# Two packed loads of constants, and weights loaded in order of use inside the first chunk, in a macaron layer with an SSD scan

**Profiler page.** The page is one execution under the profiler, slowest core; times in us unless marked ns, Lnnn a source line. Parts: engine busy times, 40 slices in busy tenths (PEclk is TensorE's granted clock), DMA queues, the critical chain, the costliest instruction groups (busy, mean ns, idle before and its releaser), DMA issues.

```text
span 2944.6 us, 54310 instructions; the slowest of 8 cores (2932.2 to 2944.6 us)
## 1 busy us (share of the span) xinstructions
PE 2723.7 (92%) x16264; PEld 1413.1 (48%) x16264; DVE 1993.0 (68%) x3475; ACT 1555.5 (53%) x2814; POOL 394.2 (13%) x850
## 2 busy tenths in 40 slices
PE   1689999999999999989999999999787999999998
PEld 1344554545455454545555454555444444444444
DVE  2447677777767777776867777686556766666664
ACT  1456566565656656555666656566453433443441
POOL 2002121111212111111212111121211000000000
PEclk9899999999999999999999999999888999999999
DMA  9834444443444344344444434443854545445531
GB/s 154 126 99 112 125 119 110 118 112 112 112 126 116 108 123 112 112 101 116 105 125 123 114 101 121 116 105 110 178 152 145 177 153 201 154 155 192 172 110 77
DMA packets 244480, 375.22 MB, mean 127 GB/s; under 512 B 143388, under 2 KB 176228, under 8 KB 234340
## 3 DMA queue, kind: packets, MB, share of 16 engines
q1 hardware_dynamic: 227956, 267.12, 30.7%
q0 software_dynamic: 16240, 104.63, 16.0%
HBM read 224.68 MB, written 155.19 MB: 129 GB/s over the span
## 4 chain that ended last, share of the span: by engine, by line
PE 87%; DMA 4%; DVE 4%; issue 3%; ACT 2%; SPq 0%; DVEq 0%; ACTq 0%
PE pb L676 27%; PE pb L714 15%; PE pb L728 15%; PE pb L701 15%; PE pb L737 3%; PE pb L808 3%; DMA sp_z<-zst 3%; PE pb L812 2%; PE pb L687 2%; PE pb L826 2%; DVE acc L1118 1%; DMA halfc<-half 1%; PE pb L768 1%; PE pb L764 1%; PE pb L789 1%
## 5 line engine op out<-in xcount | busy, mean ns | idle before, releaser
L1118 DVE SCALAR_TENSOR_TENSOR acc<-xp,cwc,acc 128x512 f32<-128x512 bf16 x768 | 571.3, 751 | 165.9 <-ACT acc L903 100.0
L676 PE MATMUL pb<-uF,wz 128*128 128x512 bf16 x2048 | 486.6, 381 | 29.2 <-ACT zst L923 29.1
L676 PE MATMUL pb<-uF,wx 128*128 128x512 bf16 x2048 | 480.4, 382 | 1.5 <-ACT uF L887 1.5
L714 PE MATMUL pb<-wf,uF 128*128 128x512 bf16 x2048 | 467.9, 381 | 3.6 <-ACT uF L887 3.6
L701 PE MATMUL pb<-xc,wr 128*128 128x512 bf16 x2048 | 463.3, 381 | 7.3 <-DMA wr<-sp_wbc 7.3
L887 ACT ACTIVATE uF<-pb 128x1024 bf16<-128x1024 bf16 x192 | 185.2, 1017 | 295.2 <-PE pb L737 294.4
L676 PEld LDWEIGHTS pb<-uF,wz 128*128 128x128 bf16 x2048 | 198.2, 98 | 259.7 <-issue 36.6
L676 PEld LDWEIGHTS pb<-uF,wx 128*128 128x128 bf16 x2048 | 201.5, 98 | 246.7 <-issue 8.4
L701 PEld LDWEIGHTS pb<-xc,wr 128*128 128x128 bf16 x2048 | 198.0, 98 | 233.7 <-issue 12.3
L714 PEld LDWEIGHTS pb<-wf,uF 128*128 128x128 bf16 x2048 | 195.3, 98 | 219.7 <-issue 8.5
L728 PE MATMUL pb<-wz,xc 128*128 128x512 bf16 x1024 | 227.3, 382 | 5.6 <-DVE xc L1301 5.6
(11 more groups left out here) (139 smaller groups left out, 3233.8 us busy)
## 6 DMA issues: line engine op xcount, KB each, us to landing
wr<-sp_wbc SPq DMA_DIRECT2D x125, 512.0 KB, 3.6
sp_xc<-xc SPq DMA_DIRECT2D x64, 512.0 KB, 4.1
sp_z<-zst SPq DMA_DIRECT2D x128, 256.0 KB, 3.0
sp_y<-xc SPq DMA_DIRECT2D x64, 512.0 KB, 5.2
xb<-x POOLq DMA_DIRECT2D x16, 1024.0 KB, 14.0
sp_x<-xb SPq DMA_DIRECT2D x16, 1024.0 KB, 4.0
wx<-sp_y POOLq DMA_DIRECT2D x8, 2048.0 KB, 10.7
wx<-sp_z POOLq DMA_DIRECT2D x8, 2048.0 KB, 12.4
```

Source lines behind the costliest of these rows:

```text
L676: mm = e.matmul(pb[:], w_[:, lo:lo + 128], uF[:, k * CH:(k + 1) * CH], start=(k == 0), stop=(k == KD - 1))
L714: mm = e.matmul(pb[:], uF[:, k * CH + tt * 128:k * CH + (tt + 1) * 128], wf[:, k * D + nh * 512:k * D + (nh + 1) * 512], start=(k == 0), s ...
L1118: e.scalar_tensor_tensor(out=acc[ot % 2][:], in0=xp[:, lo + k:lo + k + CH], scalar=cw[:, ot * 4 + k:ot * 4 + k + 1], in1=acc[ot % 2][:], o ...
```

**Starting point.**

- median of 3 runs: 2945.64 us (2945.45 to 2947.96)
- span of the profiled execution, slowest core: 2944.6 us
- spans of the 8 cores: 2932.2 to 2944.6 us
- mean granted TensorE clock, slowest core: 0.975
- busy: TensorE, VectorE, ScalarE, GpSimd: 2723.7, 1993.0, 1555.5, 394.2 us
- chain that ended last: TensorE 87%, DMA 4%, VectorE 4%

**Computes.**

```python
def layernorm(x):                      # over the last axis, eps 1e-5, no weights
    return (x - mean(x)) / sqrt(var(x) + 1e-5)
def ffn(x, weight):
    return einsum('bsi,oi->bso', x, sign(weight))
def attn(u):                           # INNER 2048, HEADS 8, HEAD_DIM 256, STATE 64
    x, z = u @ Wx.T, u @ Wz.T
    x = silu(causal_conv4(x, conv_w) + conv_b)
    b, c = x @ Wb.T, x @ Wc.T          # per head, 64 states
    dt = softplus(x @ Wdt.T + b_dt);  a = -exp(log_a)
    # per time step and head: state = exp(dt*a)*state + (dt*b) x^T;  y = c . state
    y = ssd_scan(x, b, c, dt, a) + d_param * x
    yn = (y - mean) / sqrt(var + 1e-5) * gn_w + gn_b   # mean, var per batch and head
    return (yn * silu(z)) @ Wout.T
x = x + 0.5 * ffn(layernorm(x), weight)          # x is [16, 4096, 1024] f32
x = x + attn(layernorm(x))
x = x + 0.5 * ffn(layernorm(x), weight)
```

**Change tried.**

- The 13 small constants, each a DRAM tensor and a load of its own on SyncE's queue, are packed by the host into one f32 tensor (164 columns) and one bf16 tensor (776 columns), and loaded in two DMAs. The programs read slices of these two tiles.
- The first x chunk is loaded in four pieces with a semaphore each, so that L1 of a piece waits for its own piece.
- At the start only x, wf, and the blocks 0 and 1 of wx and wz are issued, the latter after GpSimd's memsets. Blocks 2 and 3, wdt and the first three ring pieces are issued from GpSimd's walk through the steps, behind x groups 0 to 9 of chunk 0 (WLOAD).
- The load of the second chunk's x is issued behind x group 11 instead of 5, and its L1 steps move from the x groups of chunk 0 into its tail, behind the first b group.
- The two DRAM-to-DRAM copies are gone. In chunk 0 all eight ring pieces are loaded straight from f32 with a cast, and each is stored to sp_wbc from the ring ("wst"); the load that refills a slot waits for that store. From chunk 1 on the ring reads sp_wbc as before.

```diff
-        if kind == "x" and m == 0 and ot == 5:
+        if kind == "x" and m == 0 and ot in WLOAD:
+            out += [("wl", k) for k in WLOAD[ot]]
+        if kind == "x" and m == 0 and ot == 11:
             out.append(("x0", 1))
-        if kind == "x" and m + 1 < NM:
-            when = (9, 11, 13, 15) if m == 0 else (4, 7, 10, 13)
+        if kind == "x" and 0 < m < NM - 1:
+            when = (4, 7, 10, 13)
             if ot in when:
                 out.append(("L1", m + 1, when.index(ot)))
...
+WLOAD = {0: ("wx2",), 1: ("wz2",), 3: ("wx3",), 5: ("wz3",), 7: ("wdt", "wr0"),
+         8: ("wr1",), 9: ("wr2",)}
+
+
 def tail_steps(m):
     nxt = m + 1 < NM
     sq = [("sq", m - 1, h) for h in range(HEADS)] if m > 0 else []
@@ -115,16 +122,27 @@
     out = []
     if m > 0:
         out += [("yst", m - 1, j) for j in range(4)]
-    if nxt:
+    if nxt and m > 0:
         out += [("R1", m + 1), ("N1", m + 1, 0), ("N1", m + 1, 1)]
+    if m == 0:
+        out += [("wst", w_) for w_ in range(NRING)]
     out += [("dt", m), ("c1", m), ("b", m, 0)] + gate[0]
+    if m == 0:
+        out += [("wst", 3)] + [("L1", 1, tt) for tt in range(NT)]
+        out += [("R1", 1), ("N1", 1, 0), ("N1", 1, 1)]
...
+    if m == 0:
+        out.append(("wst", 4))
...
+    if m == 0:
+        out.append(("wst", 5))
     out += [("b", m, 3), ("es", m, 2), ("es", m, 3)] + sq[2:4] + [("ct", m)] + gate[3]
+    if m == 0:
+        out.append(("wst", 6))
...
+    if m == 0:
+        out.append(("wst", 7))
...
+def _places(widths):
+
+    out, lo = {}, 0
+    for name, n in widths:
+        out[name] = (lo, n)
+        lo += n
+    return out, lo
+
+
+KF_AT, KF = _places((("conv_w", KI * KCONV), ("conv_b", KI), ("gn_w", KI), ("gn_b", KI),
+                     ("d_param", HEADS), ("half", 2), ("b_dt", 1), ("log_a", 1),
+                     ("identf", 40)))
+KB_AT, KB = _places((("ident", 128), ("negr", 128), ("sel", HEADS), ("selg", 512)))
+
...
         def sp_prog(e):
-            for out, in_ in ((ident, dident), (identf, didentf), (negr, dnegr),
-                             (sel, dsel), (selg, dselg), (cw, dcw), (cb, dcb),
-                             (bdt, dbdt), (acol, dloga), (dcol, ddpar), (gnw, dgnw),
-                             (gnb, dgnb), (half, dhalf)):
-                e.dma_start(out=out[:], in_=in_).then_inc(sem["cload"], 16)
+            e.dma_start(out=kf[:], in_=dkf).then_inc(sem["cload0"], 16)
+            e.dma_start(out=kb[:], in_=dkb).then_inc(sem["cload1"], 16)
...
+                elif kind == "wst":
+                    w_ = s[1]
+                    e.wait_ge(sem[f"wd{w_}"], 16)
+                    e.dma_start(out=sp_wbc[w_ * 128:(w_ + 1) * 128, :],
+                                in_=wr[:, w_ % NRING * INNER:(w_ % NRING + 1) * INNER]
+                                ).then_inc(sem[f"wst{w_ % NRING}"], 16)
...
                 elif kind in ("b", "c"):
                     w_ = 8 * s[1] + s[2] + (4 if kind == "c" else 0) + NRING
-                    if w_ < 8 * NM:
+                    if 8 <= w_ < 8 * NM:
                         e.wait_ge(sem["big"], NBIG[s] + 1)
-                        if w_ == NRING:
-                            e.wait_ge(sem["wcast0"], 16)
-                        elif w_ == 8:
-                            e.wait_ge(sem["wcast1"], 16)
+                        if w_ < 8 + NRING:
+                            for k in (w_ - 8, w_ - NRING):
+                                e.wait_ge(sem[f"wst{k % NRING}"], 16 * (k // NRING + 1))
                         e.dma_start(
                             out=wr[:, w_ % NRING * INNER:(w_ % NRING + 1) * INNER],
                             in_=sp_wbc[w_ % 8 * 128:(w_ % 8 + 1) * 128, :]
...
         def pool_prog(e):
-            e.dma_start(out=xb[:].rearrange("p (a b) -> p a b", a=NT),
-                        in_=bass.AP(dx.tensor, 0, [[D, 128], [128 * D, NT], [1, D]])
-                        ).then_inc(sem["x0_ld"], 16)
+            for tt in range(NT):
+                e.dma_start(out=xb[:, tt * D:(tt + 1) * D],
+                            in_=bass.AP(dx.tensor, tt * 128 * D, [[D, 128], [1, D]])
+                            ).then_inc(sem[f"xf{tt}"], 16)
             for k in range(4):
                 e.dma_start(out=wf[:, k * 2 * D:(k + 1) * 2 * D],
                             in_=dWf[:, k * 2 * D:(k + 1) * 2 * D]
                             ).then_inc(sem[f"wf{k}"], 16)
-            for k in range(4):
-                for wname, dst, src in (("wx", wx, dWx), ("wz", wz, dWz)):
-                    e.dma_start(
-                        out=dst[:, k * KD * 512:(k + 1) * KD * 512], in_=src[k]
-                    ).then_inc(sem[f"{wname}{k}"], 16)
-            e.dma_start(out=wdt[:], in_=dWdt).then_inc(sem["wdt_ld"], 16)
-            for w_ in range(NRING):
-                e.dma_start(out=wr[:, w_ * INNER:(w_ + 1) * INNER],
-                            in_=dWbc[w_ * 128:(w_ + 1) * 128, :]
-                            ).then_inc(sem[f"wd{w_}"], 16)
             e.memset(cp[:], 0.0).then_inc(sem["zero"], 1)
             e.memset(btm[:], 0.0).then_inc(sem["zero"], 1)
             e.memset(onesr[:], 1.0).then_inc(sem["zero"], 1)
             e.memset(onesf[:], 1.0).then_inc(sem["zero"], 1)
             e.memset(es[:], 0.0).then_inc(sem["zero"], 1)
-            e.wait_ge(sem["cload"], 16 * NLOADS)
+            for k in range(2):
+                e.dma_start(out=wx[:, k * KD * 512:(k + 1) * KD * 512], in_=dWx[k]
+                            ).then_inc(sem[f"wx{k}"], 16)
+                e.dma_start(out=wz[:, k * KD * 512:(k + 1) * KD * 512], in_=dWz[k]
+                            ).then_inc(sem[f"wz{k}"], 16)
+            e.wait_ge(sem["cload0"], 16)
+            e.wait_ge(sem["cload1"], 16)
             for s in STEPS:
...
-                    if m == 1:
-
-                        e.dma_start(out=sp_wbc[NRING * 128:, :], in_=dWbc[NRING * 128:, :]
-                                    ).then_inc(sem["wcast0"], 16)
-                        e.dma_start(out=sp_wbc[0:NRING * 128, :], in_=dWbc[0:NRING * 128, :]
-                                    ).then_inc(sem["wcast1"], 16)
+                elif kind == "wl":
+                    name = s[1]
+                    k = int(name[2:]) if name != "wdt" else 0
+                    if name == "wdt":
+                        e.dma_start(out=wdt[:], in_=dWdt).then_inc(sem["wdt_ld"], 16)
+                    elif name[:2] == "wx":
+                        e.dma_start(out=wx[:, k * KD * 512:(k + 1) * KD * 512], in_=dWx[k]
+                                    ).then_inc(sem[f"wx{k}"], 16)
+                    elif name[:2] == "wz":
+                        e.dma_start(out=wz[:, k * KD * 512:(k + 1) * KD * 512], in_=dWz[k]
+                                    ).then_inc(sem[f"wz{k}"], 16)
+                    else:
+                        e.dma_start(out=wr[:, k * INNER:(k + 1) * INNER],
+                                    in_=dWbc[k * 128:(k + 1) * 128, :]
+                                    ).then_inc(sem[f"wd{k}"], 16)
+                elif kind in ("b", "c"):
+                    w_ = 8 * s[1] + s[2] + (4 if kind == "c" else 0) + NRING
+                    if w_ < 8:
+                        e.wait_ge(sem["big"], NBIG[s] + 1)
+                        e.wait_ge(sem[f"wst{w_ % NRING}"], 16 * (w_ // NRING))
+                        e.dma_start(out=wr[:, w_ % NRING * INNER:(w_ % NRING + 1) * INNER],
+                                    in_=dWbc[w_ * 128:(w_ + 1) * 128, :]
+                                    ).then_inc(sem[f"wd{w_}"], 16)
...
-            e.wait_ge(sem["cload"], 16 * NLOADS)
+            e.wait_ge(sem["cload0"], 16)
+            e.wait_ge(sem["cload1"], 16)
...
                 elif kind in ("b", "c"):
                     _, m, i = s
                     w_ = 8 * m + i + (4 if kind == "c" else 0)
-                    if w_ < NRING:
+                    if w_ < 8:
                         e.wait_ge(sem[f"wd{w_}"], 16)
                     else:
-                        e.wait_ge(sem[f"wb{w_ % NRING}"], 16 * (w_ // NRING))
+                        e.wait_ge(sem[f"wb{w_ % NRING}"], 16 * ((w_ - 8) // NRING + 1))
...
                     _, m, tt = s
                     nst += 2
-                    if tt == 0:
-                        e.wait_ge(sem["x0_ld"], 16 * (m + 1))
+                    if m == 0:
+                        e.wait_ge(sem[f"xf{tt}"], 16)
+                    elif tt == 0:
+                        e.wait_ge(sem["x0_ld"], 16 * m)
```

More of the change, by code:

```diff
@@ L285, in build_program @@
     dWz = nc.dram_tensor("Wz", [4, 128, KD * 512], F32, kind="ExternalInput").ap()
-    dcw = nc.dram_tensor("conv_w", [128, KI * KCONV], F32, kind="ExternalInput").ap()
-    dcb = nc.dram_tensor("conv_b", [128, KI], F32, kind="ExternalInput").ap()
     dWbc = nc.dram_tensor("Wbc", [8 * 128, INNER], F32, kind="ExternalInput").ap()
     dWdt = nc.dram_tensor("Wdt", [128, KI * RW], F32, kind="ExternalInput").ap()
```

(62 more changed lines are left out.)

**Predicted.** TensorE bounds the kernel at 92% busy, but waits in the first 160 us, where the change acts. 25 + 27.8 + 2 - 5 - 3, about 47 us; 2945.6 - 47 = 2899 us, 8 in 10 between 2884 and 2914.

**After the run.** Change in run time: -1.1%.

| | before | changed |
|---|---|---|
| median, measured together | 2946.40 us | 2920.75 us (lowest 2913.61) |
| ratio to before, 95% interval | 1 | 0.9892 (0.9865 to 0.9920) |
| span of the profiled execution | 2944.6 us | 2919.2 us |
| first wf matmul | 63.10 us | 35.04 us |
| first x group of chunk 0 | 84.92 us | 58.95 us |

The changed kernel is faster by 1.08%, 31.8 us by the ratio (0.0108 x 2946.4, interval 23.6 to 39.8) and 25.7 us by the medians. A few runs of either kernel, in which one die ran at a lower clock, are left out of the ratio but not of the medians. The prediction said 2899 us and 47 us less; the measured median lies outside its range. The four lines of start times in the table show where the time comes from, and that 30.6 us are won when chunk 1 begins (227.57 - 197.00); behind that point the programs are the same.

What follows compares the result with a forecast made beforehand.

Steps and rivals of the forecast that it cites:

- the second one: TensorE's later wait in chunk 0 against zst, put down to the bulk copies beside the z store: removed, 27.8 us.
- The start: First wait of TensorE: two constant loads take about 6 us, first wf matmul moves from 63.1 to about 37.9: 25 us.
- the next gate: At the start, behind the constants: last piece of wf, issued by 4.0 us, at worst 24.7 us to landing, so 28.7 us.
- The held store: Chunk 0: z store issued at 113.69 us took 41.67 us beside the bulk copies; without them the 27.8 us wait goes.
- 2 us of slow clock behind it, 29.8 us: Behind the zst wait: first 8 matmuls took 3.57 us, not 1.73, at granted clock 0.50; 2 us more gained.
- the strongest way to end slower: Weight loads among z stores hold these up: two waits of 28 us, late ring loads, 2954 us; slower: 0.02.
- its own 30 us for late ring loads: Within the way to end slower: ring loads that come late cost 30 us more.
- an estimated 3 us, shared with the ring loads: Ring loads from f32, later ones after the stores, and z stores beside weight loads: minus 3 us, an estimate.
- The tail: Tail of chunk 0: minus 5 us for L1 steps ahead of its transposes, minus 3 us for ring loads and z stores.
- 5 for the layer norm statistics: Four L1 steps of 1.45 us ahead of the tail's first transposes, one 3.45 us Wb group as cover: minus 5 us.
- 3 for ring and stores: Ring loads from f32, later ones after the stores, z stores beside weight loads: minus 3 us, an estimate.

**Why the direction was right and the size wrong.**

The change took 1.08% off (ratio 0.9892, 0.9865 to 0.9920), some 26 to 32 us, where 47 us were forecast. The main causes of the gain are two: the first matmul of the first feed-forward part (the first wf matmul) starts at 35.0 us instead of 63.1, and the wait of TensorE in chunk 0 behind a held store of z fell from 27.8 to 14.4 us. The step that failed is the second one: it was forecast to fall to nothing.

- **The start: right in mechanism, 3 us too small.** The forecast had the thirteen constant loads as the gate, wf as the next gate, and a first wf matmul at 37.9 us; it came at 35.04. The last wf piece landed at 26.3 us instead of the 28.7 taken from the kernel before. With thirteen loads again and all else changed, the constants landed at 41.4 us and that matmul started at 57.9 us, so that 22.9 of the 28.1 us are the packing; the rest is most likely the shorter queue of weight loads, which no run isolates. That the two packed loads landed at 5.9 us, where about 6 were forecast, is luck: the forecast priced them at a thirteenth each of the 37.67 us that followed the last of the thirteen issues, but the runs show no price per load. The thirteen took turns with the weight loads packet for packet (1099 packets against 1197 from 8 to 41 us), and the two were through before the weight loads had filled the engines (288 packets against 44).
- **Behind the start: a small term left out.** The 64 wf matmuls took 16.08 us instead of 13.99, because in the first 4 us they follow each other every 0.43 us, and then every 0.22 us. It is the pace of half clock (the matmuls behind the wait for z, at a granted clock of 0.50, come as slowly), but the granted clock in the record is 1.00 there, and with the thirteen loads, where they start at 57.9 us, the 64 took 13.99 again; so the cause of it stays open. From the first wf matmul to the first x group it is 23.9 us instead of 21.8: minus 2.1 us.
- **The held store: the step that failed.** The forecast took the bulk copies (the two DRAM-to-DRAM copies of Wb and Wc) for the only thing that held the z store, and so counted the whole wait of 27.8 us and 2 us of slow clock behind it, 29.8 us. The stage from the first x group to dt became 12.8 us shorter (88.7 to 75.9). The bulk copies are gone, but the change puts its weight loads beside the same stores: the z store issued at 75.4 us took 26.6 us, TensorE stood for 14.4 us, and the first 8 matmuls behind took 3.57 us again, at a granted clock of 0.50. That was foreseen only as the strongest way to end slower, as two waits of 28 us; it came as one of 14.4. (The 2954 us given for that way leave out its own 30 us for late ring loads: 2945.6 - 25 + 28 + 5 + 30 is about 2984.) Moving two blocks each of wx and wz to the start cut the wait to 3.6 us and the time to 2902.16 us. Leaving the loads where they were and moving the xc stores of chunk 0 into the tail removed the wait wholly, with a ratio of 0.9845 to the kernel before (0.9821 to 0.9869). So it takes both together: weight loads in flight, and ahead of the z store in its queue an xc store of 512 rows of 1 KB, which takes turns with them packet for packet (809 packets of the stores' queue against 679 of the loads' in 27 us). An estimate from the turns of 0.75 us counted from 80 to 92 us: the 32 rows that this store has for each of the 16 engines hold the z store for 24 us. With either one taken away most or all of the loss, 12.5 and 16.9 us at the first x group of chunk 1, is won back, and the fastest run of each took 2901 us, close to the 2899 us forecast. No run puts the copies back alone; that the wait is 14.4 us and no longer 27.8 is read from the traces.
- **Beside the bulk copies it was the copies.** In the kernel before, with the xc stores moved away in the same manner, the z store still took 37.2 us and TensorE waited 22.9 us; the time fell by 0.2% (ratio 0.9959 to 0.9999). The turns are the same as beside weight loads, but a packet of the copies is 32.8 KB and takes about 4.7 us (64 packets with 2.10 MB in 19 us, on 16 engines). A z store of 128 rows has 8 for each engine, and 8 turns of 4.7 us make 37.6 us, an estimate, against 37.2 measured. The forecast was right on what held the store before; it failed in carrying nothing of it over to the new loads but an estimated 3 us, shared with the ring loads.
- **The tail: right in sum, by one cause in place of two.** Minus 8 us were forecast, 5 for the layer norm statistics of the second chunk moved into the tail and 3 for ring and stores. The tail (dt to the first x group of chunk 1) grew from 54.0 to 62.1 us, 8.2 us: 6.2 us of waiting of TensorE for the normalised rows, and 2 us of slow clock behind it. The ring loads from f32 and their stores cost nothing; no wait of TensorE for them is in the trace. No run put the statistics back, so this split rests on the trace alone.

Together: 28.1 - 2.1 + 12.8 - 8.2 = 30.6 us at the first x group of the second chunk, which is also what its start times give (227.57 - 197.00). The timed medians differ by 25.7 us and the ratio says 31.8 with an interval from 23.6 to 39.8, so nothing has to be sought behind chunk 0.

The waits of TensorE from 133 to 300 us in the changed kernel (total, times, longest) show the tail:

```profile
PE pb L779 <- DVE ut L1141: 6.2, 1, 6.2
PE pb L868 <- DVE btm L1245: 3.9, 1, 3.9
PE pb L729 <- ACT xc L957: 1.4, 1, 1.4
```

Nothing in it waits for wr. The timeline of TensorE there shows the slow clock behind the 6.2 us:

```profile
138.31 3.62 PE L743 MATMUL pb<-xc,wr 128*128 128x512 bf16 x16
148.08 1.87 PE L779 MATMUL pb<-kbc,ut 128*128 128x128 bf16 x16 [6.15 <-DVE ut L1141]
149.74 4.71 PE L743 MATMUL pb<-xc,wr 128*128 128x512 bf16 x16
154.29 1.06 PE L779 MATMUL pb<-kbc,ut 128*128 128x128 bf16 x16
155.18 3.62 PE L743 MATMUL pb<-xc,wr 128*128 128x512 bf16 x16
```

The 16 transposes take 1.87 us and then 1.06, a group of Wb 4.71 us and then 3.62. The granted clock is 0.50 from 148 to 150 us and 1.00 from 152 us on:

```profile
148.00:150.00 2.00, 1.92 (x17) 1.84 (x18) 0.94 (x2) 0.76 (x1) 0.00 (x0) 0.50 0.54 221
...
152.00:154.00 2.00, 2.00 (x11) 0.89 (x10) 1.90 (x5) 0.57 (x1) 0.00 (x0) 1.00 0.00 0
```

Its columns are the stretch, its length, the busy time of TensorE, its weight loads, VectorE, ScalarE and GpSimd, the granted clock, the DMA share and GB/s.

What stays open: the half pace of the first wf matmuls at a recorded clock of 1.00, and the split of the tail, which no run tested.
